# Filling a block-diagonal operand of an attention kernel by SBUF-to-SBUF transfers on SyncE instead of ScalarE copies

## The chip, the cores and the metric

The kernel runs on the 8 cores of one Trainium2 chip. Each core computes two sequences of the batch of 16 and holds all weights; the cores do not exchange data. The metric is the time of one launch in microseconds (us) of device time, taken on the slowest core; below 1% a difference counts as none here.

## What is computed

One layer on x of 16 sequences x 1024 tokens x 256 channels, float32. First linear attention in causal form, 16 heads of 16 channels:

```python
x = x + attention(layernorm(x)); x = x + ffn(layernorm(x))
# attention: q, k, v = x @ Wq.T, x @ Wk.T, x @ Wv.T; phi = elu + 1 of q and k
attn  = (phi_q . phi_k) * causal mask      # within a chunk of tokens
inter = phi_q . sum of phi_k v over the chunks before
y = (inter + attn @ v) / clip(phi_q . sum of phi_k + attn.sum, 1e-6) @ Wo.T
# ffn: xr, xk are mixes of x and x shifted by one token
out = sigmoid(xr @ W_r) * (relu(xk @ W_k)**2 @ W_v)
```

## The kernel before

**Groups.** A core's 2048 tokens are cut into 8 groups (MACROS, index m) of 256 tokens, each of two tiles (t) of 128. A tile has four chunks of 32 tokens. The program is written out by hand for each engine, and the engines are tied by semaphores alone. It is a software pipeline: in iteration i of the main loops the projections, scores and state of group i are made, together with the attention output and the first half of the feed-forward part of group i-1 and the rest of that of group i-2.

**Matrix products.** Each float32 product is made of three passes in a rounded format: every operand is split into a rounded part (hi, by a ScalarE copy) and a rest (lo, by VectorE or GpSimd: operand minus hi). by_feature (line 812) and by_token (line 821) issue twelve matmuls for each projection. turn_x, turn_keys, turn_y and turn_x2 transpose on TensorE.

**The two value operands.** The values v of a group come out of TensorE in ps_v (PSUM), tokens on the 128 partitions. values_for_state (line 402; copies on line 412) makes four ScalarE copies into v_state: copy c holds the rows up to chunk c, so that one matmul gives running sums (state_products, line 870). values_for_pairs (line 414; copies on line 419) makes sixteen ScalarE copies of 32 partitions x 128 elements into v_pair, 4 chunks times 4 slots: for a chunk c, slot s of the partitions 32s to 32s+31 holds the values of heads in slot s, and everything else is zero. A head has 17 columns (VW), the last of which is one, so that the denominator comes out of the same product. GpSimd clears the two buffers of each operand once (clear_buffers, line 338), and VectorE writes the ones once (ones_columns, line 546).

**attend(m, t)** (line 916) uses v_pair: 32 small matmuls of the masked scores with it (line 934) and up to 16 of q with the running state (line 946), all into one PSUM bank ps_y. For tile 0 it waits for all the copies into v_pair, for tile 1 it waits until VectorE's normalise (lines 623 to 637) has taken tile 0 out of that bank (yn). In the last group tile 1 has a bank of its own and waits for the state.

**The order around the change.** TensorE in iteration i: queries(i), attend(i-1, 0), ffn_keys(i-2), attend(i-1, 1), keys(i), values(i), turn_y(i-1), ffn_gate(i-2), turn_keys(i), project_out(i-1), scores and state_products of tile 0, turn_x(i+1), ffn_values(i-2), turn_x2(i-1), scores and state_products of tile 1. ScalarE: relu and exp of q, xr_hi, relu_k and two squares, relu and exp of k, yT_hi, v_state x4, k_par x2, tanh, v_pair x16, xT_hi(i+1) (round_x, line 376), x2T(i-1) in two copies (keep_x2T, line 433), xk_hi(i-1). VectorE at the end of an iteration: x2 and its statistics, probs and state of tile 0, xn2, xT_lo(i+1) (rest_x, line 584), gated(i-2) (gate, line 692), shift(i-1) (time_shift, line 667), xk(i-1) (mix, line 674), probs of tile 1; at the start of the next: xk_lo, state of tile 1, xr, yn of tile 0, phi_q. GpSimd: xr_lo, q_par, rstd, act_lo, rstd, and out_sb(i-2) = gated + x2 (residual, line 318), for which it waits for gated.

**SyncE** issues the loads of x (four buffers), of the seven weights and of the two mu vectors; then for m from 4 on: wait for x2_ready, load x of group m, wait for out_ready, store the output of group m-4 (lines 253 to 277).

Of the kernel before, what the change touches and what calls it, by code (L numbers as in the profile page):

```python
# [28 lines left out]
P = 128  # L29
HEADS = 16  # L30
# [14 lines left out]
def build(nc, x, w_q, w_k, w_v, w_o, f_r, f_k, f_v, mu_r, mu_k, out):  # L45
# [10 lines left out]
    with ctx:  # L56
# [42 lines left out]

        v_state = sb("v_state", [P, 2, TILES, CHUNKS, HEADS, VW])  # L100

        v_pair = sb("v_pair", [P, 2, CHUNKS, TILES, KB, 2, SLOTS, VW])

# [72 lines left out]
        x_in = [sem(f"x_in{n}") for n in range(4)]  # L176
        out_stored = [sem(f"out_stored{n}") for n in range(2)]


# [63 lines left out]
        CONSTS = 4 + SLOTS  # L243
        ONES = CHUNKS + SLOTS
        COPIES = CHUNKS + CHUNKS * SLOTS

# [6 lines left out]
        @block.sync  # L253
        def _(sp):

            sp.dma_start(x_sb[:, 0], x_m[0]).then_inc(x_in[0], 16)
            weights = (w_q, w_k, w_v, w_o, f_r, f_k, f_v)
            for n, w in enumerate(weights):
                if n == len(EARLY):
                    sp.dma_start(x_sb[:, 1], x_m[1]).then_inc(x_in[1], 16)  # L260
                sp.dma_start(w_nat[:, n], w.rearrange("(b p) n -> p b n", p=P)).then_inc(w_in[n], 16)
            with nc.allow_non_contiguous_dma(reason="two short vectors, once"):
                sp.dma_start(mu_r_sb[:, :], mu_r.rearrange("(b p) -> p b", p=P)).then_inc(mu_in, 16)
                sp.dma_start(mu_k_sb[:, :], mu_k.rearrange("(b p) -> p b", p=P)).then_inc(mu_in, 16)
            for m in range(2, 4):
                sp.dma_start(x_sb[:, m], x_m[m]).then_inc(x_in[m], 16)
            for m in range(4, MACROS):
                sp.wait_ge(x2_ready, m - 3)
                sp.dma_start(x_sb[:, m % 4], x_m[m]).then_inc(x_in[m % 4], 16)
                sp.wait_ge(out_ready, m - 3)  # L270
                sp.dma_start(out_m[m - 4], out_sb[:, m % 2]).then_inc(out_stored[m % 2], 16)
            for m in range(MACROS - 4, MACROS):
                sp.wait_ge(out_ready, m + 1)
                sp.dma_start(out_m[m], out_sb[:, m % 2]).then_inc(out_stored[m % 2], 16)

            for n in range(2):
                sp.wait_ge(out_stored[n], 16 * (MACROS // 2))
# [89 lines left out]
        def _(act):  # L367
# [34 lines left out]
            def values_for_state(m):  # L402

                act.wait_ge(pe_v, m + 1)
                if m < 2:
                    act.wait_ge(v_ones, ONES * (m + 1))
                else:
                    act.wait_ge(pe_y, 2 * (m - 1))
                heads = ps_v.rearrange("p t (h d) -> p t h d", d=DH)
                for c in range(CHUNKS):  # L410
                    rows = slice(0, (c + 1) * CHUNK)
                    a.activation(v_state[rows, m % 2, :, c, :, 0:DH], heads[rows], ACT.Copy).then_inc(v_ready, 1)  # L412

            def values_for_pairs(m, chunks):

                pairs = ps_v.rearrange("p t (b s r d) -> p (t b) s r d", s=SLOTS, r=2, d=DH)
                for c in chunks:
                    for slot in range(SLOTS):
                        a.activation(  # L419
                            v_pair[slot * CHUNK:(slot + 1) * CHUNK, m % 2, c].rearrange(  # L420
                                "p t b r s w -> p (t b) r s w")[:, :, :, slot, 0:DH],
                            pairs[c * CHUNK:(c + 1) * CHUNK, :, slot], ACT.Copy).then_inc(v_ready, 1)

# [56 lines left out]
            for i in range(MACROS):  # L480
# [12 lines left out]
                if i >= 2:  # L493
                    half_sigmoid(i - 2)
                values_for_pairs(i, range(CHUNKS))
                if i + 1 < MACROS:
# [17 lines left out]
        def _(dve):  # L514
# [31 lines left out]
            def ones_columns(n):  # L546

                dve.wait_ge(v_zeroed, 3 * (n + 1))
                for c in range(CHUNKS):
                    v.memset(v_state[0:(c + 1) * CHUNK, n, :, c, :, DH:VW], 1.0).then_inc(v_ones, 1)  # L550
                for slot in range(SLOTS):
                    v.memset(v_pair[slot * CHUNK:(slot + 1) * CHUNK, n, :, :, :, :, slot, DH:VW]
                             .rearrange("p c t b r w -> p (c t b r) w"), 1.0).then_inc(v_ones, 1)

# [233 lines left out]
        def _(pe):  # L788
# [81 lines left out]
            def state_products(m, t):  # L870

                n = TILES * m + t
                if t == 0:
                    pe.wait_ge(v_ready, COPIES * m + CHUNKS)
                    pe.wait_ge(k_par_ready, 2 * (m + 1))
                if n >= 1:
                    pe.wait_ge(state_ready, n)
                heads = v_state[:, m % 2, t].rearrange("p c (b g r) w -> p b g r c w", b=KB, r=2)
                fresh = n % SEQ_TILES == 0
# [36 lines left out]
            def attend(m, t):  # L916
# [3 lines left out]
                if t == 0:  # L920
                    pe.wait_ge(v_ready, COPIES * (m + 1))
                    if m >= 1:
# [5 lines left out]
                for half in range(2):  # L928
                    for blk in range(KB):
                        for low in range(2):  # L930
                            for par in range(2):
                                c, g = 2 * half + low, half * PAIRS + SLOTS * blk
                                rows = slice((2 * low + par) * CHUNK, (2 * low + par + 1) * CHUNK)
                                mm(ps_y[n][rows, g:g + SLOTS], probs[:, t, c, blk, par],  # L934
                                   v_pair[:, m % 2, c, t, blk, par],
                                   start=half == 0 and blk == 0, stop=False, skip_group_check=True)
# [41 lines left out]
            def ffn_keys(m):  # L978

                pe.wait_ge(xk_lo_ready, m + 1)  # L980
                if live(m + 1):
                    pe.wait_ge(v_ready, COPIES * (m + 2))
                else:
# [107 lines left out]
```

## Time and profile before

| | us |
|---|---|
| time, median of 3 runs | 208.75 (208.26 to 209.56) |
| the profiled execution's own time | 208.84 |
| its span, first to last instruction, core 2 (slowest) | 207.1 |
| spans of the eight cores | 205.2 to 207.1 |
| busy: PE / VectorE / ScalarE / GpSimd | 175.3 / 146.8 / 117.2 / 68.1 |

The profile is one execution, recorded on every core; the page shows the slowest core. PE is TensorE's matmuls, DVE is VectorE, ACT is ScalarE, POOL is GpSimd, SP is SyncE. The granted clock of TensorE was 0.98 to 0.99 of full speed on all cores. A row of the timeline gives start, duration, engine, line, operation, output and inputs, how many instructions are merged in it, and in brackets how long the engine had stood idle and what released it. "Issue" in the chain is time in which the engine waited for nothing that the profile shows.

### The profile page before, as it was taken

The page shows a single profiled execution, that of the slowest core. Times are in us where ns is not written, and L with a number is a line of the kernel's source. Part 1 is how long each engine was busy: PE and PEld are TensorE (multiplying, and loading weights), DVE is VectorE, ACT ScalarE, POOL GpSimd, SP SyncE. Part 2 cuts the span into 40 slices and gives each one's busy share as a digit, 9 for nine tenths or more (in the row PEclk, how much of TensorE's full clock was granted, in tenths as well). Part 3 has the DMA queues.
Part 4 walks back from the last instruction along what each step waited for, and adds up shares of the span by engine and source line. Part 5 has one row for each costly group of instructions (what it writes and reads, how often), then busy time and mean ns, then how long its engine had stood idle before and what let it go on. Part 6 is the DMA issues. An engine that isn't in the chain of part 4 may idle for free.

```text
span 207.1 us, 7692 instructions; the slowest of 8 cores (205.2 to 207.1 us)
## 1 busy us (share of the span) xinstructions
PE 175.3 (85%) x3320; PEld 157.4 (76%) x3320; DVE 146.8 (71%) x346; ACT 117.2 (57%) x295; POOL 68.1 (33%) x62
## 2 busy tenths in 40 slices
PE   0479689999999988998899979997999799788772
PEld 0269568998888878887888778886888698678761
DVE  4875994747866797579857895789668756763852
ACT  2225654279568935893489357936693759424240
POOL 3904900401072136313541345133613261205200
PEclk9999969999999999999999999999999999979999
DMA  5960000002000030002100120001000100100101
GB/s 128 234 196 0 2 3 3 3 2 57 3 0 3 3 95 13 2 3 67 41 0 5 51 59 0 3 17 41 0 3 3 54 5 3 54 0 0 55 0 51
DMA packets 6834, 6.52 MB, mean 32 GB/s; under 512 B 912, under 2 KB 6800, under 8 KB 6800
## 3 DMA queue, kind: packets, MB, share of 16 engines
q1 hardware_dynamic: 6800, 6.03, 10.2%
q8 instruction: 26, 0.43, 1.0%
q14 instruction: 8, 0.07, 0.1%
HBM read 3.93 MB, written 2.10 MB: 29 GB/s over the span
## 4 chain that ended last, share of the span: by engine, by line
ACT 31%; PE 27%; DVE 25%; issue 13%; DMA 1%; POOL 1%; DVEq 0%; ACTq 0%; POOLq 0%
ACT v_pair L419 15%; PE bank L812 11%; PE bank L821 7%; ACT v_state L412 6%; DVE xn L581 5%; DVE shift L671 3%; DVE xr L682 3%; PE bank_y L934 3%; PE bank_y L946 2%; DVE state L617 2%; ACT xT_hi L381 2%; ACT k_par L397 2%; PE bank L956 2%; DVE xk L682 2%; DVE gated L698 2%
## 5 line engine op out<-in xcount | busy, mean ns | idle before, releaser
L419 ACT ACTIVATE v_pair<-bank 32x128 f32<-32x128 f32 x128 | 35.0, 274 | 3.0
L581 DVE TENSOR_SCALAR xn<-x_sb,mv,rstd 128x256 f32<-128x256 f32 x16 | 19.2, 1241 | 10.2 <-POOL rstd L304 10.2
L304 POOL TENSOR_TENSOR rstd<-ve,minus_half 128x2 f32<-128x2 f32 x16 | 11.1, 697 | 43.6 <-DVE ve L567 43.4
L329 POOL TENSOR_TENSOR xr_lo<-xr,xr_hi 128x512 fp32r<-128x512 f32 x7 | 11.9, 1696 | 37.6 <-ACT xr_hi L449 37.6
L311 POOL TENSOR_TENSOR q_par<-phi_q,par_mask 128x1024 f32<-128x1024 f32 x8 | 15.1, 1893 | 21.5 <-DVE phi_q L595 21.5
L910 PE MATMUL bank_scores<-q_par,phi_k 32*32 32x64 f32 x1024 | 18.4, 221 | 0.1
L323 POOL TENSOR_TENSOR out_sb<-gated,x 128x512 f32<-128x512 f32 x7 | 10.9, 1562 | 21.0 <-DVE gated L698 21.0
L910 PEld LDWEIGHTS bank_scores<-q_par,phi_k 32*32 32x32 f32 x1024 | 15.7, 109 | 2.7 <-issue 1.2
L449 ACT ACTIVATE xk_hi<-xk 128x512 fp32r<-128x512 f32 x8 | 5.1, 632 | 21.8 <-DVE xk L682 21.8
L650 DVE TENSOR_TENSOR x<-x_sb,bank_y 128x512 f32<-128x512 f32 x8 | 5.5, 688 | 15.5 <-PE bank_y L821 15.5
L412 ACT ACTIVATE v_state<-bank 32x512 f32<-32x512 f32 (+3 forms) x32 | 16.1, 575 | 0.5 <-PE bank L821 0.5
L812 PE MATMUL bank<-xT_hi,w_hi 128*128 128x256 f32 x64 | 15.3, 322 | 0.8 <-DVE xT_lo L587 0.8
L812 PE MATMUL bank<-xT_hi,w_lo 128*128 128x256 f32 x64 | 13.7, 297 | 0.0
L812 PE MATMUL bank<-xT_lo,w_hi 128*128 128x256 f32 x64 | 13.7, 297 | 0.0
L388 ACT ACTIVATE k_relu<-bank 128x512 f32<-128x512 f32 x8 | 4.8, 601 | 15.5 <-PE bank L812 15.5
L934 PE MATMUL bank_y<-v_pair,probs 128*32 128x68 f32 x480 | 10.2, 225 | 3.5 <-DVE yn L633 3.5
L812 PEld LDWEIGHTS bank<-xT_hi,w_hi 128*128 128x128 f32 x64 | 10.6, 205 | 3.3 <-issue 2.3
L812 PE MATMUL bank<-xk_hi,w_hi 128*128 128x256 f32 x32 | 7.7, 325 | 5.7 <-DVE xk_lo L690 5.7
L587 DVE TENSOR_TENSOR xT_lo<-bank,xT_hi 128x512 fp32r<-128x512 f32 x8 | 5.5, 692 | 9.9 <-ACT xT_hi L381 9.9
L934 PEld LDWEIGHTS bank_y<-v_pair,probs 128*32 128x32 f32 x480 | 8.0, 109 | 5.6 <-issue 4.6
L682 DVE SCALAR_TENSOR_TENSOR xk<-shift,mu_k_sb,x2T 128x256 f32<-128x256 f32 x16 | 11.6, 764 | 0.3
L617 DVE TENSOR_TENSOR state<-bank_kv,pair_mask 128x544 f32<-128x544 f32 x16 | 11.5, 717 | 0.0
(142 smaller groups left out, 503.3 us busy)
## 6 DMA issues: line engine op xcount, KB each, us to landing
x_sb<-in_L_attn_x_dram SPq DMA_DIRECT2D x8, 256.0 KB, 2.9
out_dram<-out_sb SPq DMA_DIRECT2D x8, 256.0 KB, 2.2
w_nat<-in_L_attn_W_q_dram SPq DMA_DIRECT2D x1, 256.0 KB, 4.5
w_nat<-in_L_attn_W_k_dram SPq DMA_DIRECT2D x1, 256.0 KB, 5.8
w_nat<-in_L_attn_W_v_dram SPq DMA_DIRECT2D x1, 256.0 KB, 6.4
w_nat<-in_L_attn_W_o_dram SPq DMA_DIRECT2D x1, 256.0 KB, 6.8
w_nat<-in_L_ffn_W_r_dram SPq DMA_DIRECT2D x1, 256.0 KB, 7.8
w_nat<-in_L_ffn_W_k_dram SPq DMA_DIRECT2D x1, 256.0 KB, 8.0
```

The lines of the kernel that those rows point to most:

```text
L304: g.tensor_tensor(out[:, :], ve[:, :], minus_half[:, :], ALU.pow).then_inc(signal, 1)
L311: g.tensor_tensor(q_par[:, m % 2].rearrange("p b g r q -> p (b g) r q"), phi_q[:, :, :].rearrange("p b (g q) -> p (b g) q", q=CHUNK).unsqu ...
L329: g.tensor_tensor(lo[:, :], src[:, :], hi[:, :].bitcast(F32), ALU.subtract).then_inc(signal, 1)
L412: a.activation(v_state[rows, m % 2, :, c, :, 0:DH], heads[rows], ACT.Copy).then_inc(v_ready, 1)
L419: a.activation(v_pair[slot * CHUNK:(slot + 1) * CHUNK, m % 2, c].rearrange("p t b r s w -> p (t b) r s w")[:, :, :, slot, 0:DH], pairs[c * ...
L581: v.tensor_scalar(xn1[:, t], x_sb[:, m % 4, t], mv1[:, t, 0:1], rstd1[:, t:t + 1], ALU.subtract, ALU.mult).then_inc(xn1_ready, 1)
L617: v.tensor_tensor(state[:, n % STATES].rearrange("p b c (g w) -> p (b c) g w", g=SLOTS), ps_kv.rearrange("p b (c w) -> p (b c) w", c=CHUNK ...
L682: v.scalar_tensor_tensor(out=out[:, c], in0=shift[:, c], scalar=mu[:, c:c + 1], in1=x2T[:, m % 2, c, 0:MACRO], op0=ALU.mult, op1=ALU.add). ...
L812: last = mm(ps[:, m], w[:, n, c, m * P:(m + 1) * P], o[:, c], start=j == 0, stop=j == len(parts) - 1)
L821: last = mm(ps[:, t], o[:, c, t * P:(t + 1) * P], w[:, n, c], start=j == 0, stop=j == len(parts) - 1)
L910: last = mm(bank_scores[rows, t, at:at + 2 * CHUNK], phi_k[rows, blk, first:first + CHUNK], q_par[rows, m % 2, blk, t * CHUNKS + c].rearra ...
L934: mm(ps_y[n][rows, g:g + SLOTS], probs[:, t, c, blk, par], v_pair[:, m % 2, c, t, blk, par], start=half == 0 and blk == 0, stop=False, ski ...
```

## The change

v_pair is no longer written by ScalarE. The first v_state copy of a group is now the one that covers all 128 rows (c = 3), and as soon as it is done SyncE issues sixteen transfers from that part of v_state to v_pair, 32 partitions x 4 runs of 34 elements (136 bytes) each. The ones come along from v_state, so VectorE's memsets of ones into v_pair go. To make a run contiguous, v_pair has its slot dimension outside the parity, and v_state its chunk dimension outside the tile. Each buffer of v_pair has a semaphore, and attend of tile 0 waits for it. In SyncE's order the sixteen transfers of group m-2 stand between the load of x of group m and the store of group m-4; those of the last two groups stand ahead of the last four stores. The other waits on v_ready count only the four copies of a group now.

```diff
-        v_state = sb("v_state", [P, 2, TILES, CHUNKS, HEADS, VW])
+        v_state = sb("v_state", [P, 2, CHUNKS, TILES, HEADS, VW])
-        v_pair = sb("v_pair", [P, 2, CHUNKS, TILES, KB, 2, SLOTS, VW])
+        v_pair = sb("v_pair", [P, 2, CHUNKS, TILES, KB, SLOTS, 2, VW])
...
+        v_paired = [sem(f"v_paired{n}") for n in range(2)]
...
-        ONES = CHUNKS + SLOTS
-        COPIES = CHUNKS + CHUNKS * SLOTS
+        SPREADS = CHUNKS * SLOTS
...
+            def spread_values(m):
+
+                sp.wait_ge(v_ready, CHUNKS * m + 1)
+                if m < 2:
+                    sp.wait_ge(v_zeroed, 3 * (m + 1))
+                else:
+                    sp.wait_ge(pe_y, 2 * (m - 1))
+                for c in range(CHUNKS):
+                    heads = v_state[c * CHUNK:(c + 1) * CHUNK, m % 2, CHUNKS - 1].rearrange(
+                        "p t (b s r) w -> p (t b) s (r w)", b=KB, r=2)
+                    for slot in range(SLOTS):
+                        pairs = v_pair[slot * CHUNK:(slot + 1) * CHUNK, m % 2, c].rearrange(
+                            "p t b s r w -> p (t b) s (r w)")
+                        sp.dma_start(pairs[:, :, slot], heads[:, :, slot]).then_inc(v_paired[m % 2], 16)
+
             for m in range(2, 4):
                 sp.dma_start(x_sb[:, m], x_m[m]).then_inc(x_in[m], 16)
+            for m in range(2):
+                spread_values(m)
             for m in range(4, MACROS):
                 sp.wait_ge(x2_ready, m - 3)
                 sp.dma_start(x_sb[:, m % 4], x_m[m]).then_inc(x_in[m % 4], 16)
+                spread_values(m - 2)
                 sp.wait_ge(out_ready, m - 3)
                 sp.dma_start(out_m[m - 4], out_sb[:, m % 2]).then_inc(out_stored[m % 2], 16)
+            for m in range(MACROS - 2, MACROS):
+                spread_values(m)
...
-                    act.wait_ge(v_ones, ONES * (m + 1))
+                    act.wait_ge(v_ones, CHUNKS * (m + 1))
...
-                for c in range(CHUNKS):
+                for c in reversed(range(CHUNKS)):
                     rows = slice(0, (c + 1) * CHUNK)
-                    a.activation(v_state[rows, m % 2, :, c, :, 0:DH], heads[rows], ACT.Copy).then_inc(v_ready, 1)
-
-            def values_for_pairs(m, chunks):
-
-                pairs = ps_v.rearrange("p t (b s r d) -> p (t b) s r d", s=SLOTS, r=2, d=DH)
-                for c in chunks:
-                    for slot in range(SLOTS):
-                        a.activation(
-                            v_pair[slot * CHUNK:(slot + 1) * CHUNK, m % 2, c].rearrange(
-                                "p t b r s w -> p (t b) r s w")[:, :, :, slot, 0:DH],
-                            pairs[c * CHUNK:(c + 1) * CHUNK, :, slot], ACT.Copy).then_inc(v_ready, 1)
+                    a.activation(v_state[rows, m % 2, c, :, :, 0:DH], heads[rows], ACT.Copy).then_inc(v_ready, 1)
...
-                values_for_pairs(i, range(CHUNKS))
...
-                for slot in range(SLOTS):
-                    v.memset(v_pair[slot * CHUNK:(slot + 1) * CHUNK, n, :, :, :, :, slot, DH:VW]
-                             .rearrange("p c t b r w -> p (c t b r) w"), 1.0).then_inc(v_ones, 1)
...
-                    pe.wait_ge(v_ready, COPIES * m + CHUNKS)
+                    pe.wait_ge(v_ready, CHUNKS * (m + 1))
...
-                    pe.wait_ge(v_ready, COPIES * (m + 1))
+                    pe.wait_ge(v_paired[m % 2], 16 * SPREADS * (m // 2 + 1))
...
-                                   v_pair[:, m % 2, c, t, blk, par],
+                                   v_pair[:, m % 2, c, t, blk, :, par],
...
-                    pe.wait_ge(v_ready, COPIES * (m + 2))
+                    pe.wait_ge(v_ready, CHUNKS * (m + 2))
```

## Rows read from the trace of the kernel before

**Rows 1.** The page's chain that ended last, by line.

```profile
ACT v_pair L419 15%; PE bank L812 11%; PE bank L821 7%; ACT v_state L412 6%; DVE xn L581 5%; DVE shift L671 3%; DVE xr L682 3%; PE bank_y L934 3%; PE bank_y L946 2%; DVE state L617 2%; ACT xT_hi L381 2%; ACT k_par L397 2%; PE bank L956 2%; DVE xk L682 2%; DVE gated L698 2%
```

**Rows 2.** TensorE's timeline: first pair block of each tile 1; start us, us, engine line.

```profile
58.27 0.68 PE L934 MATMUL bank_y<-v_pair,probs 128*32 128x68 f32 x32 [0.21 <-DVE yn L633]
...
100.72 0.68 PE L934 MATMUL bank_y<-v_pair,probs 128*32 128x68 f32 x32 [0.66 <-DVE yn L633]
...
164.41 0.68 PE L934 MATMUL bank_y<-v_pair,probs 128*32 128x68 f32 x32 [0.66 <-DVE yn L633]
```

**Rows 3.** Timeline of one group; wait before a row and its releaser in brackets.

```profile
84.82 2.01 ACT L412 ACTIVATE v_state<-bank 32x512 f32<-32x512 f32 x4
...
87.73 4.75 ACT L419 ACTIVATE v_pair<-bank 32x128 f32<-32x128 f32 x16
...
92.23 0.66 PE L975 MATMUL bank<-ident,xn 128*128 128x128 f32 x4
...
92.51 0.60 ACT L381 ACTIVATE xT_hi<-bank 128x512 fp32r<-128x512 f32 x1
...
93.00 0.59 ACT L437 ACTIVATE x2T<-bank 128x512 f32<-128x512 f32 x1
...
93.14 0.69 DVE L587 TENSOR_TENSOR xT_lo<-bank,xT_hi 128x512 fp32r<-128x512 f32 x1 [0.96 <-ACT xT_hi L381]
...
93.48 0.21 ACT L441 ACTIVATE x2T<-x2T 128x2 f32<-128x2 f32 x1
...
93.75 0.68 DVE L698 SCALAR_TENSOR_TENSOR gated<-tanh_r,bank 128x512 f32<-128x512 f32 x1
...
94.34 0.69 DVE L671 TENSOR_TENSOR shift<-x2T 128x512 f32<-128x512 f32 x1
...
94.50 1.67 POOL L323 TENSOR_TENSOR out_sb<-gated,x 128x512 f32<-128x512 f32 x1 [3.44 <-DVE gated L698]
...
95.06 1.79 DVE L682 SCALAR_TENSOR_TENSOR xk<-shift,mu_k_sb,x2T 128x256 f32<-128x256 f32 x2
...
96.31 0.68 PE L934 MATMUL bank_y<-v_pair,probs 128*32 128x68 f32 x32
...
98.37 0.39 PE L812 MATMUL bank<-xk_hi,w_hi 128*128 128x256 f32 x1 [0.75 <-DVE xk_lo L690]
```

**Rows 4.** Line 682, the xk halves, whole run: duration ns min/median/max.

```profile
L682 DVE SCALAR_TENSOR_TENSOR xk<-shift,mu_k_sb,x2T x16: 470/482/1394, 53.5 to 195.5; 128x256 f32<-128x256 f32 x16
```

**Rows 5.** Timeline of the tail: last v_state and pair blocks; out_sb and shift.

```profile
169.73 2.01 ACT L412 ACTIVATE v_state<-bank 32x512 f32<-32x512 f32 x4
...
178.77 0.66 PE L934 MATMUL bank_y<-v_pair,probs 128*32 128x68 f32 x32
...
181.17 0.68 PE L934 MATMUL bank_kv<-v_pair,probs 128*32 128x68 f32 x32 [1.11 <-DVE state L617]
...
193.22 1.30 POOL L323 TENSOR_TENSOR out_sb<-gated,x 128x512 f32<-128x512 f32 x1 [1.88 <-DVE gated L698]
...
193.61 1.45 DVE L671 TENSOR_TENSOR shift<-x2T 128x512 f32<-128x512 f32 x1 [0.47 <-ACT x2T L441]
```

**Rows 6.** SyncE's timeline, three issues; DMA issues by line, KB each, us to landing.

```profile
1.79 0.47 SPq L261 DMA_DIRECT2D w_nat<-in_L_attn_W_k_dram  x1
2.31 0.47 SPq L261 DMA_DIRECT2D w_nat<-in_L_attn_W_v_dram  x1
...
5.55 0.97 SPq L263 DMA_DIRECT2D mu_r_sb<-in_L_ffn_mu_r_dram  x1
...
x_sb<-in_L_attn_x_dram SPq DMA_DIRECT2D x8, 256.0 KB, 2.9
out_dram<-out_sb SPq DMA_DIRECT2D x8, 256.0 KB, 2.2
```

**Rows 7.** SyncE's DMA queue (q1): whole run, then 70 to 100 us; packets, MB, share.

```profile
q1 hardware_dynamic: 6800, 6.03, 10.2%
...
q1 hardware_dynamic: 1088, 1.05, 11.7%
```

More of the change, by code:

```diff
@@ L549, in ones_columns @@
                 for c in range(CHUNKS):
-                    v.memset(v_state[0:(c + 1) * CHUNK, n, :, c, :, DH:VW], 1.0).then_inc(v_ones, 1)
-                for slot in range(SLOTS):
-                    v.memset(v_pair[slot * CHUNK:(slot + 1) * CHUNK, n, :, :, :, :, slot, DH:VW]
-                             .rearrange("p c t b r w -> p (c t b r) w"), 1.0).then_inc(v_ones, 1)
+                    v.memset(v_state[0:(c + 1) * CHUNK, n, c, :, :, DH:VW], 1.0).then_inc(v_ones, 1)
             def statistics(src, stats, signal):
@@ L877, in state_products @@
                     pe.wait_ge(state_ready, n)
-                heads = v_state[:, m % 2, t].rearrange("p c (b g r) w -> p b g r c w", b=KB, r=2)
+                heads = v_state[:, m % 2, :, t].rearrange("p c (b g r) w -> p b g r c w", b=KB, r=2)
                 fresh = n % SEQ_TILES == 0
```

## The prediction

> **What bounds the kernel now.** I read the chain that ended last first, by line [rows 1]: the sixteen pair copies of ScalarE (v_pair, line 419) are its largest entry, 15% of the span. That is a share of a chain, not a gain, so the next view is the order of time of TensorE's chain around the wait that recurs [rows 2]. The attend of tile 1 starts at 58.27, at 100.72 two groups on and at 164.41 three more on: (164.41 - 58.27) / 5 = 21.23 us a group, and in all but the first of them TensorE has stood 0.66 us for VectorE's yn. The kernel is a loop between engines with this period, and the question is what of the loop the copies hold up.
>
> The timeline of one group [rows 3] answers it. ScalarE is packed from 84.82 to 93.69: four v_state copies (2.01), the k_par copies and the tanh, sixteen v_pair copies (87.73 to 92.48, 4.75 us, 0.30 from start to start), then xT_hi at 92.51 and the two x2T copies. TensorE is packed over the same stretch. Only at 93 does something wait for ScalarE: VectorE, done with xn2 at 92.18, stood 0.96 us for xT_hi. From there the loop runs on VectorE: xT_lo 93.14, gated 93.75, shift 94.34, xk 95.06 (two instructions in 1.79), then xk_hi on ScalarE at 96.89, xk_lo, and ffn_keys on TensorE at 98.37, which stood 0.75 us for it; 2.35 us later comes the attend at 100.72. So of the 4.75 us of copies only their last part is in the loop.
>
> **Part 1: the copies go (gain).** TensorE's turn_x for the next group lies before ffn_values (twelve matmuls, like those of ffn_keys, which end 0.66 ahead of 100.72 and so take 1.69) and turn_x2 at 92.23, so it ends near 90.5; without the copies xT_hi is done by 91.2 and no longer late. Next in line for xT_lo is VectorE itself: xn2 ends at 92.18, and xT_lo can issue about 0.07 before that (neighbours overlap by that: xT_lo at 93.14 takes 0.69 and gated starts at 93.75). Thus xT_lo 92.10, gated 92.71, ending 93.39 (its product from TensorE ended at 92.2, before turn_x2). That is 1.04 us earlier than now. But shift needs x2T: turn_x2 ends at 92.23 + 0.66 = 92.89, the x2T copies start at 92.93 and end 0.69 later (93.00 to 93.69 today), at 93.62. So shift could start 0.70 earlier than its 94.34.
>
> There is a second condition. GpSimd adds the output (out_sb, 94.50, 1.67 us) as soon as gated is done, and the first half of xk takes 1.39 instead of 0.48 us while it runs [rows 4]: the pair ends at 96.85, where 0.88 would have ended it at 95.94. With gated done at 93.39 GpSimd starts at 93.46, now ahead of shift. The row nearest to that order is in the tail [rows 5]: out_sb at 193.22 for 1.30, shift at 193.61 took 1.45 instead of 0.69 and ended 0.54 after out_sb. So: out_sb 93.46 to 94.75, shift ends 95.29, xk from 95.33 for 0.88 to 96.21, against 96.85: **0.64 us a group**. Bounds: 0.26 if out_sb takes its 1.67 there (95.13 + 0.54 + 0.04 + 0.88 = 96.59), about 1.6 if nothing blocks (shift 93.64, xk ending 95.25). I take 0.64, since the tail row has the same two instructions in the same order. After xk the chain to the attend is unchanged (probs, state and xr follow on VectorE without a gap), so TensorE's wait before the attend moves with it.
>
> The stretch holds five times (from 58.27 to 164.41): 5 x 0.64 = 3.2 us. Before it there is no out_sb yet, and TensorE stood only 0.21 ahead of the attend at 58.27 [rows 2]; I take 0.3 for the groups before that together (ends 0 and 0.6). The eight short memsets of ones into v_pair go as well; they run in the start, in front of work of VectorE that waits for TensorE's products anyway, and I count them at nothing (at most a few tenths once, if that cover is not there). Part 1: 3.5 us.
>
> **Part 2: the transfers come (cost).** They start when the first v_state copy is done. That copy now comes first in the order and covers all 128 rows: 84.82 + 0.6 = 85.42. The data must be there at attend of tile 0, 96.31: 10.9 us. Sixteen issues on SyncE [rows 6]: the weight loads issued in 0.47, 0.52 apart, a tiny mu transfer took 0.97. Nearest is 0.47, as it has the same kind of access pattern (partitions, a few rows, a contiguous run); the mu issue came tenth, into a full queue. From issue to landing the transfers of 256 KB have 2.2 (store) and 2.9 (load); a transfer of 17 KB should be near the lower, 1.7 to 2.4. Whole: 15 x 0.51 + 2.1 = 9.8 us, 1.1 inside the 10.9. The upper end is 15 x 1.01 + 2.4 = 17.6; below 10.9 every value costs the same nothing.
>
> Do the DMA engines keep up? Each transfer is 32 x 4 = 128 runs of 136 bytes, eight to each of 16 engines and one to signal. SyncE's queue shows over the whole run 6800 packets [rows 7], which took 10.2% of 16 x 207.1, 338 us; between 70 and 100 us, where all are runs of 1 KB but 64, 1088 took 11.7% of 16 x 30, 56.2 us, so at most 55 ns each. The 23 transfers of 256 KB are 5888 packets of 1 KB; they leave 15 us to the other 912: 17 ns each, or at most 30 for the 512 of four bytes (mu) if the 400 signals (16 for each of 25 transfers) cost nothing. 136 bytes lie close to the small end, 33 ns by a straight line, at most 55: nine are 0.30, at most 0.50 us, under the 0.51 between issues. I take no backlog.
>
> If they are late by L, what does it cost? TensorE stands 0.75 + 0.66 in the rest of the group, of which 0.64 is given to the gain: some 0.75 of L is free, then it costs one for one; break-even is L = 1.4, a fill of 12.3 us, 0.68 an issue. SyncE has nothing urgent behind them: the x load of that group goes out ahead, and the store behind waits for out_sb at 94.8 anyway, when the sixteenth issue (93.6) is over; x loads behind it are for two groups on.
>
> In the last group there is less room: v_state starts at 169.73, so the pairs land at 170.3 + 9.8 = 180.1, and attend of tile 0 wants them at 178.77 [rows 5]. It runs 1.24 us (96.31 and the gap behind it: 98.37 - 0.75 - 96.31 = 1.31, less the overlap of its pipeline) and ends at 181.3, where tile 1 started at 181.17: 0.2 lost, if they land on time 0, at the upper end of the fill 7.9. I count no gain of shift there, as no xT_hi stands in front of it.
>
> TensorE reads rows 34 elements apart instead of 17, and v_state is only laid out in another order, with the same counts of elements: taken at zero. Were each of the sixteen blocks of 32 (0.68) a tenth longer, it would be 16 x 0.07 = 1.1 us; there is nothing in it to gain.
>
> **Sum.** 208.84 (the profiled execution: 207.1 span and 1.7 around it, 0.1 above the median of 208.75) - 3.5 + 0.2 = 205.5, by the median 205.4. I say **205.4**, own range 203.6 to 206.7.
>
> **The rivals.** *Slow small transfers (slower).* Place: attend of tile 0, on v_paired, in every group; price: the issues back up to the 0.97 of the mu rows, for whatever reason. Fill 17.4 us, L = 6.5, per group +6.5 - 0.75 - 0.64 = +5.1: 25 in five groups. The first two and the last have the same lateness with other slack (7.7 in the last); 6 each is my estimate: 25 + 18 = +43, **252**. It decides from 0.68 us an issue or 57 ns a packet; at 0.8 an issue (14.7 us, L = 3.8) it is +2.4 a group, 12 in five and 3 in each of the others, +21, 230. For it: no row has a 136-byte run, and many issues follow each other; against: the small packets' bound of 30 ns. The Trainium skill (DMA: Bandwidth & Descriptors, Rules for kernel authors, and Specifications) speaks for this rival: transfers under 64 KB are mostly overhead and should be merged, and runs below 512 bytes make the engine read, modify and write. With sixteen fixed costs of its 2 us laid end to end the fill would be 32 us; the rows against that are the issues of the start, which went out every 0.52 us while the first were under way.
>
> *The cover moves (no change).* xT_hi comes early, but out_sb started earlier holds shift and xk for its full 1.67, or the fill is late by 1 to 1.5: 0 to 0.26 a group, 5 x 0.26 + 0.3 = 1.6, less 0.2 in the last group, **207.3**. For it: the xk pair's 1.79 in five groups shows how fully that add blocks; against: the tail row.
>
> *Nothing blocks (faster still).* xk ends 1.6 earlier; then TensorE's own queue is next: the attend of tile 0 ends at 97.55 and ffn_keys, 1.69 long, at 99.3, so the attend of tile 1 moves by at most 1.4: five times 1.4, 0.3 and -0.2 give **201.7**. Against: both rows of this pair show blocking.
>
> **Chances.** Forecast 0.55, slow transfers 0.22, cover moves 0.17, nothing blocks 0.06. No change that a measurement of this kernel can tell is within 1%, 206.7 to 210.8. Faster by more: 0.55 + 0.06 + a little of the third, 0.62; within 1%: 0.16; slower: 0.22. Range 203.2 to 214: it leaves out most of "nothing blocks" and of the slow transfers, keeping their mild end.
>
> **What would show it.** Right: a period near 20.6 between attends of tile 1; xT_hi right after turn_x; xT_lo without a wait; gated near 92.7 and the shift lengthened by out_sb; sixteen issues 0.51 apart; no wait of TensorE for a DMA except in the last group; ScalarE 38 us less busy. Wrong: a wait of TensorE's line 934 for v_pair transfers in every group, issues of 0.7 us or more, a shift that still starts at 94.3.

## The result and the profile after

The kernel after takes 233.85 us (median of 4 runs, 232.25 to 234.66) against 209.02 (208.26 to 209.56) for the kernel before: ratio 1.118, 95% interval 1.115 to 1.121. Forecast was 205.4. In some executions of any kernel the cores of one die are granted less clock and take longer; the ratios and intervals here leave such executions out. The profiled execution took 232.25, with a span of 230.5 on core 0; the others have 222.8 to 229.9.

The chain that ended last, by engine, on the page of after. ScalarE, whose v_pair line was the largest entry before [rows 1], is all but gone from it, and SyncE's queue (SPq) is in it:

```profile
PE 52%; DVE 23%; issue 14%; SPq 5%; DMA 2%; ACT 2%; POOL 0%; DVEq 0%; POOLq 0%
```

TensorE's timeline of after, the blocks of attend's first product (line 941 now), tile 1 of groups 1 and 2, then tile 0 and tile 1 of group 3, tile 1 of group 6 and both of the last; it answers to [rows 2]:

```profile
64.65 0.69 PE L941 MATMUL bank_y<-v_pair,probs 128*32 128x68 f32 x32
...
88.06 0.69 PE L941 MATMUL bank_y<-v_pair,probs 128*32 128x68 f32 x32
...
107.50 0.69 PE L941 MATMUL bank_y<-v_pair,probs 128*32 128x68 f32 x32 [2.92 <-issue]
...
111.84 0.69 PE L941 MATMUL bank_y<-v_pair,probs 128*32 128x68 f32 x32
...
182.81 0.83 PE L941 MATMUL bank_y<-v_pair,probs 128*32 128x68 f32 x32
...
201.31 1.13 PE L941 MATMUL bank_y<-v_pair,probs 128*32 128x68 f32 x32 [3.81 <-issue]
...
203.48 1.14 PE L941 MATMUL bank_kv<-v_pair,probs 128*32 128x68 f32 x32
```

The wait has moved from tile 1 to tile 0. The profile names no releaser for it ("issue"), but the landings in the trace do: the last of the sixteen transfers had landed 0.09 to 0.14 us ahead of the attend of tile 0, in all eight groups of all eight cores. Where the 23.4 us between the spans (230.5 - 207.1) lie: up to the attend at 64.65 (58.27 before) 6.4, in the five groups to 182.81 (118.2 against 106.1) 12.0, behind that 5.0. The period of a group is 23.6 us.

The timeline of group 3 in after, beside [rows 3]:

```profile
93.39 2.02 ACT L433 ACTIVATE v_state<-bank 128x512 f32<-128x512 f32 x4
...
94.01 12.17 SPq L279 DMA_DIRECT2D v_pair<-v_state  x16
...
98.64 0.60 ACT L402 ACTIVATE xT_hi<-bank 128x512 fp32r<-128x512 f32 x1 [2.22 <-PE bank L844]
...
100.30 0.69 DVE L594 TENSOR_TENSOR xT_lo<-bank,xT_hi 128x512 fp32r<-128x512 f32 x1
100.45 0.66 PE L982 MATMUL bank<-ident,xn 128*128 128x128 f32 x4 [0.43 <-DVE xn L671]
100.90 0.69 DVE L705 SCALAR_TENSOR_TENSOR gated<-tanh_r,bank 128x512 f32<-128x512 f32 x1
...
101.67 1.28 POOL L344 TENSOR_TENSOR out_sb<-gated,x 128x512 f32<-128x512 f32 x1 [2.75 <-DVE gated L705]
101.87 1.63 DVE L678 TENSOR_TENSOR shift<-x2T 128x512 f32<-128x512 f32 x1 [0.28 <-ACT x2T L452]
...
103.53 0.88 DVE L689 SCALAR_TENSOR_TENSOR xk<-shift,mu_k_sb,x2T 128x256 f32<-128x256 f32 x2
```

Part 1 of the prediction is there as written: xT_hi waits for TensorE and no longer for ScalarE's copies, xT_lo starts without a wait, out_sb starts ahead of shift and shift takes 1.63. Part 2 is not: the first issue starts at 94.01, right behind the first v_state copy (93.39 + 0.6), the sixteenth ends at 106.2, and attend begins at 107.50. The fill, from the first issue to that attend, took 13.5 us, against the 10.9 that were there. The transfers' group, by SyncE's line (duration of an issue, then issue to landing):

```profile
L279 SPq DMA_DIRECT2D v_pair<-v_state x128: 585/602/2243, 23.0 to 199.4; - x128
...
DMA to landing us min/median/max: 1.8/1.9/3.7
```

So an issue is 0.60 (0.645 from start to start), and in most groups one or two are much longer: in this one 1.86 and 0.88. 15 x 0.645 is 9.7, the two long ones add 1.5, a gap of 0.4 without an issue (97.82 to 98.25) the next, the last landing 1.9: 13.5, as the row says.

A second thing came with the wait. TensorE stood still for 2.9 us ahead of 107.50, and soon after it had started again it was granted less clock (windows of after: us, busy of PE, PEld, DVE, ACT, POOL, granted clock, DMA share, GB/s):

```profile
107.50:109.30 1.80, 1.80 (x49) 1.57 (x49) 0.00 (x0) 0.46 (x1) 1.19 (x1) 0.66 0.81 236
109.30:111.90 2.60, 2.60 (x16) 2.46 (x20) 2.41 (x10) 0.00 (x0) 1.03 (x2) 0.58 0.06 20
111.90:118.00 6.10, 6.10 (x90) 5.93 (x90) 4.62 (x8) 4.15 (x8) 2.93 (x3) 1.00 0.01 3
```

0.58 is a stretch mostly at 1.2 GHz, the lower of the two levels (1.00 is 2.4 GHz); the waits of 0.75 and 0.66 before had left the clock at 1.00 over the five groups. In the chain of after (start, us) the state block and ffn_keys stand at the lower level, and their next counterparts at the full one:

```profile
108.19 1.10 PE bank_y L953 x16
109.29 2.62 PE bank L819 x12
...
112.53 0.63 PE bank_y L953 x16
113.16 1.62 PE bank L819 x12
```

That is 0.47 + 1.00 = 1.5 us a group, right in the stretch in which the slack was counted.

### The profile page after: what moved, and what is told of

It is laid out like the page before. It is cut to its first block, busy times and chain, and to the rows that moved or that the text cites. A ratio compares the mean times of both kernels' runs of the same rounds, so it can differ in the third digit from the quotient of the medians.

```text
span 230.5 us, 7692 instructions; the slowest of 8 cores (222.8 to 230.5 us)
## 1 busy us (share of the span) xinstructions
PE 183.9 (80%) x3320; PEld 167.0 (72%) x3320; DVE 151.3 (66%) x338; ACT 84.4 (37%) x167; POOL 64.0 (28%) x62
## 3 DMA queue, kind: packets, MB, share of 16 engines
HBM read 3.93 MB, written 2.10 MB: 26 GB/s over the span
## 4 chain that ended last, share of the span: by engine, by line
PE 52%; DVE 23%; issue 14%; SPq 5%; DMA 2%; ACT 2%; POOL 0%; DVEq 0%; POOLq 0%
PE bank L819 18%; PE bank L828 11%; PE bank_y L953 5%; PE bank_y L828 5%; SPq L279 5%; PE bank_y L941 5%; DVE shift L678 5%; DVE stats L565 3%; PE bank L982 2%; DVE xn L588 2%; DVE xn L671 2%; DVE x L657 2%; DVE probs L611 2%; PE bank L963 2%; DVE state L624 2%
## 5 line engine op out<-in xcount | busy, mean ns | idle before, releaser
L941 PE MATMUL bank_y<-v_pair,probs 128*32 128x68 f32 x480 | 11.5, 241 | 24.7 <-issue 22.9
L350 POOL TENSOR_TENSOR xr_lo<-xr,xr_hi 128x512 fp32r<-128x512 f32 x7 | 8.9, 1270 | 46.0 <-ACT xr_hi L460 46.0
L634 DVE TENSOR_SCALAR den<-bank_y 128x16 f32<-128x16 f32 x15 | 2.6, 173 | 27.0 <-PE bank_y L953 27.0
L433 ACT ACTIVATE v_state<-bank 128x512 f32<-128x512 f32 (+3 forms) x32 | 16.1, 592 | 0.4 <-PE bank L828 0.4
L465 ACT ACTIVATE relu_k<-bank 128x512 f32<-128x512 f32 x8 | 4.8, 599 | 29.5 <-PE bank L819 29.5
L678 DVE TENSOR_TENSOR shift<-x2T 128x512 f32<-128x512 f32 x8 | 11.3, 1412 | 3.6 <-ACT x2T L452 3.6
L344 POOL TENSOR_TENSOR out_sb<-gated,x 128x512 f32<-128x512 f32 x7 | 9.0, 1280 | 15.9 <-DVE gated L705 15.9
L953 PE MATMUL bank_y<-state,q_par 128*64 128x68 f32 x232 | 13.0, 265 | 0.0
L611 DVE TENSOR_TENSOR probs<-bank_scores,causal 128x512 f32<-128x512 f32 x16 | 11.0, 689 | 2.1 <-PE bank_scores L917 1.8
L819 PE MATMUL bank<-xk_hi,w_hi 128*128 128x256 f32 x32 | 10.6, 429 | 1.8 <-DVE xk_lo L697 1.8
```

What stands on the lines that cost most here:

```text
L433: a.activation(v_state[rows, m % 2, c, :, :, 0:DH], heads[rows], ACT.Copy).then_inc(v_ready, 1)
L611: v.tensor_tensor(probs[:, t].rearrange("p c b r q -> p (c b r) q"), bank_scores[:, t].rearrange("p (g q) -> p g q", q=CHUNK), causal[:, : ...
L678: v.tensor_tensor(shift[:, :], x2T[:, b, :, 1:1 + MACRO], x2T[:, b, :, 0:MACRO], ALU.subtract).then_inc(shift_ready, 1)
L819: last = mm(ps[:, m], w[:, n, c, m * P:(m + 1) * P], o[:, c], start=j == 0, stop=j == len(parts) - 1)
L941: mm(ps_y[n][rows, g:g + SLOTS], probs[:, t, c, blk, par], v_pair[:, m % 2, c, t, blk, :, par], start=half == 0 and blk == 0, stop=False, ...
L953: last = mm(ps_y[n][2 * low * CHUNK:2 * (low + 1) * CHUNK, g:g + SLOTS], q_par[:, m % 2, blk, t * CHUNKS + c].rearrange("p r q -> p (r q)" ...
```

## The experiments

Theory: the copies' removal gives what Part 1 says; the fill of v_pair, bound by SyncE's issues, is late in every group; the clock adds to it. Rivals: the DMA engines, which move the data, bind and not the issues; the transfers disturb other work; the removal gives nothing.

**Only the first two groups filled.**

```diff
-                spread_values(m - 2)
...
-            for m in range(MACROS - 2, MACROS):
-                spread_values(m)
...
-                    pe.wait_ge(v_paired[m % 2], 16 * SPREADS * (m // 2 + 1))
+                    pe.wait_ge(v_paired[m % 2], 16 * SPREADS)
```

> The kernel after, with the transfers of groups 0 and 1 only; from group 2 on attend multiplies with the values of those two groups, so the values of the later groups are left out of the products within a chunk. Theory (the late fill of v_pair and what the wait does to TensorE's clock is the whole loss, and the removal of the copies is worth what the prediction said): no TensorE wait for v_pair from group 2 on, granted clock 0.98 again, period between attends of tile 1 near 20.6 us. The first two groups and their waits stay (some 3 us in all), the last group's wait goes: 206 to 210 us. Rival (the removal of ScalarE's copies gives nothing, another wait takes their place): period 21.2, 210 to 213. Rival (the stride of v_pair's rows or the new layout slows TensorE): blocks of line 941 at full clock above 0.69 us and a period above 21.5.

Measured 211.2 us, 1.011 times before (1.007 to 1.014), a little above the expected interval and inside that of the first rival, so the period has to decide between them. TensorE's timeline, tile 1 of groups 1, 2 and 6:

```profile
64.20 1.03 PE L938 MATMUL bank_y<-v_pair,probs 128*32 128x68 f32 x32
...
84.38 0.70 PE L938 MATMUL bank_y<-v_pair,probs 128*32 128x68 f32 x32 [0.66 <-DVE yn L637]
...
166.91 0.70 PE L938 MATMUL bank_y<-v_pair,probs 128*32 128x68 f32 x32 [0.66 <-DVE yn L637]
```

(166.91 - 84.38) / 4 = 20.63 us a group, 20.54 in the last ones, against 21.23: Part 1 is worth 0.6 to 0.7 a group, and the rival that it gives nothing falls. The first two groups, still filled late, hold the attend at 64.20 (58.27 before), 5.9 instead of the 3 that I expected from them; that puts the total above before. The block of line 938 is 0.69 to 0.70 at the full clock, against 0.68 before: the new stride costs 0.02 a block at most.

**The same, with transfers into a spare buffer.** As above, but from group 2 on the transfers go to a buffer that nobody reads and count on a semaphore of their own

```diff
-                        pairs = v_pair[slot * CHUNK:(slot + 1) * CHUNK, m % 2, c].rearrange(
+                        pairs = (v_pair if m < 2 else v_spare)[slot * CHUNK:(slot + 1) * CHUNK, m % 2, c].rearrange(
```

> As the kernel with transfers for groups 0 and 1 only, but the sixteen transfers of every later group are issued as in the kernel after, into a spare buffer that nobody reads (the values of groups 2 to 7 are again left out of the products within a chunk). Theory (the transfers cost only by being waited for): within 1 us of the run without them, issues still 0.60 us each with one longer one a group. Rival (the transfers slow TensorE, VectorE or the fetch of instructions by sharing memory or queues): the period is longer than in that run by 0.5 us or more.

Measured 210.6 us, ratio 1.008 (1.005 to 1.011), 0.6 below the run without them, and the two intervals overlap. Transfers that nobody waits for cost nothing that can be measured; the loss is the wait.

**TensorE kept at work while it waits.** Twenty matmuls whose result nobody reads stand ahead of the wait:

```diff
+                    for k in range(20):
+                        mm(bank_y[:, 256:512], w_hi[:, WQ, k % 2, 0:P], w_hi[:, WQ, k % 2], start=True, stop=True,
+                           skip_group_check=True)
                     pe.wait_ge(v_paired[m % 2], 16 * SPREADS * (m // 2 + 1))
```

> The kernel after with 20 matmuls of 128x256 on unused data, into a part of the bank that is not read, ahead of attend's wait for the transfers, so that TensorE works while it waits. Theory (the wait of 2.9 us drops the clock to half, and ffn_keys takes 2.62 instead of 1.62 us and the state block 1.10 instead of 0.62 for it): both blocks return to the short times, the granted clock to 0.98, and a group gains 1.0 to 1.4 us, 223 to 227 us in all. Rival (the clock follows something else, or the stretch after the wait is bound by VectorE's yn anyway): the same 233 or more.

Measured 228.5 us (227.7 to 230.0), ratio 1.095 (1.091 to 1.100): about 5 below the kernel after, somewhat less than expected (223 to 227). TensorE's timeline of its slowest core, tile 1 of group 2, then both of group 3 and both of group 5:

```profile
86.22 0.69 PE L944 MATMUL bank_y<-v_pair,probs 128*32 128x68 f32 x32
...
106.07 0.70 PE L944 MATMUL bank_y<-v_pair,probs 128*32 128x68 f32 x32 [0.95 <-DMA v_pair<-v_state]
...
108.94 0.69 PE L944 MATMUL bank_y<-v_pair,probs 128*32 128x68 f32 x32
...
152.03 0.69 PE L944 MATMUL bank_y<-v_pair,probs 128*32 128x68 f32 x32 [1.84 <-DMA v_pair<-v_state]
...
155.96 1.12 PE L944 MATMUL bank_y<-v_pair,probs 128*32 128x68 f32 x32
```

From tile 0 to tile 1 it is 2.87 us in group 3, against 4.34 in after (107.50 to 111.84): the clock's 1.5 us. The group takes 22.72. In group 5, where 1.84 us of wait were left, it is 3.93, and the block at 155.96 takes 1.12: the 1.5 are back. So the clock is a real part, about 5 us of the whole by this run, in which it still fell in the last three groups; the late fill itself is the larger part.

**How many transfers.** Eight, four and twelve ScalarE copies beside eight, twelve and four transfers; the chunks go out in reverse order, and the rest of the diff is the copies' own semaphore and their ones:

```diff
+        COPIED = 8
-        SPREADS = CHUNKS * SLOTS
+        SPREADS = CHUNKS * SLOTS - COPIED
...
+                        if c * SLOTS + slot < COPIED:
+                            continue
                         sp.dma_start(pairs[:, :, slot], heads[:, :, slot]).then_inc(v_paired[m % 2], 16)
...
+                for k in range(COPIED):
+                    c, slot = k // SLOTS, k % SLOTS
+                    a.activation(v_pair[...], pairs[c * CHUNK:(c + 1) * CHUNK, :, slot], ACT.Copy).then_inc(v_copied, 1)
```

> Eight of the sixteen (chunks 2 and 3) by transfers, eight (chunks 0 and 1) by ScalarE copies as in the kernel before. Theory (the fill is bound by the issues on SyncE, 0.64 us each plus one of about 1.2 us more, and then 1.9 to land; only the last microsecond of the copies was in the loop): fill 7 to 8.3 us against the 10.9 that are there, ScalarE reaches xT_hi 2.4 us earlier, no wait for v_pair except perhaps none at all, period 20.6, total 204.5 to 206.5, faster than both kernels. Rival (DMA engines or landing bind, not the issues): fill above 11 us and a wait at line 941. Rival (the copies' removal gives nothing): 208 to 210.

> Twelve transfers and four ScalarE copies (chunk 0). Theory (the fill is the number of issues times 0.64, one longer issue of about 1.2 more, and 1.9 to land, against 10.9 of room in a group and 0.75 of slack behind it): fill 9.0 to 10.2 us, no lasting wait at attend of tile 0 except in the last group, period 20.5, 204.8 to 206.5. Rival (the wait grows in proportion to the number of transfers from the first on): halfway between eight transfers (205.0) and sixteen (233.9), 215 or more.

> Four transfers and twelve ScalarE copies. Theory (only the last 1.0 us of the copies was in the loop, since VectorE stood 0.96 us for xT_hi): four copies fewer, 1.2 us, are enough; period 20.5 to 20.6, 204.8 to 205.6, the same as with eight. Rival (the gain is in proportion to ScalarE's time freed): a quarter of the copies gone gives half of what eight gave, 207.

| transfers / copies | us | ratio to before, interval |
|---|---|---|
| 16 / 0 (after) | 233.85 | 1.118 (1.115 to 1.121) |
| 12 / 4 | 208.8 (207.4 to 209.9, the 6 of 10 runs in the ratio) | 0.998 (0.995 to 1.002) |
| 8 / 8 | 204.97 | 0.981 (0.980 to 0.982) |
| 4 / 12 | 205.37 | 0.982 (0.980 to 0.985) |

Four copies fewer give as much as eight (205.4 and 205.0): only the last microsecond of ScalarE's stretch was in the loop. The version with eight is faster than both kernels. Its timeline, all engines:

```profile
83.70 2.01 ACT L437 ACTIVATE v_state<-bank 128x512 f32<-128x512 f32 x4
...
84.33 5.11 SPq L283 DMA_DIRECT2D v_pair<-v_state  x8
...
86.61 2.34 ACT L444 ACTIVATE v_pair<-bank 32x128 f32<-32x128 f32 x8
...
92.32 1.28 POOL L348 TENSOR_TENSOR out_sb<-gated,x 128x512 f32<-128x512 f32 x1 [2.38 <-DVE gated L724]
92.52 1.63 DVE L697 TENSOR_TENSOR shift<-x2T 128x512 f32<-128x512 f32 x1 [0.28 <-ACT x2T L466]
...
95.16 0.69 PE L961 MATMUL bank_y<-v_pair,probs 128*32 128x68 f32 x32
...
98.92 0.69 PE L961 MATMUL bank_y<-v_pair,probs 128*32 128x68 f32 x32 [0.66 <-DVE yn L659]
```

The eight land near 91, four microseconds before 95.16. Tile 1 stood at 78.38 a group earlier: 20.54. With twelve the expectation (204.8 to 206.5) was missed. The issues of ordinary length fit (11 x 0.645 + 1.9 = 9.0), but the long ones differ from group to group: the twelve took 8.43 us in one and 11.23 in another. TensorE stood 1.6 to 2.3 us ahead of the attend of tile 0 in four groups. Not all of that is issues: the landings differ too. In the group of the attend at 97.44 the last issue, of 0.60, started at 93.20 and landed 4.1 us later, 0.1 ahead of the attend. Rows of SyncE and TensorE, and the landings of SyncE's line over the run:

```profile
64.61 8.43 SPq L283 DMA_DIRECT2D v_pair<-v_state  x12
...
97.44 0.69 PE L961 MATMUL bank_y<-v_pair,probs 128*32 128x68 f32 x32 [1.74 <-issue]
...
106.25 11.23 SPq L283 DMA_DIRECT2D v_pair<-v_state  x12
...
DMA to landing us min/median/max: 1.8/1.9/4.2
```

**Two issuing engines.** SyncE issues chunks 2 and 3, ScalarE the others, where its copies stood:

```diff
-                for c in range(CHUNKS):
+                for c in range(CHUNKS // 2, CHUNKS):
...
+                for c in range(CHUNKS // 2):
+                    for slot in range(SLOTS):
+                        act.dma_start(pairs[:, :, slot], heads[:, :, slot]).then_inc(v_paired[m % 2], 16)
```

> Sixteen transfers, eight issued by SyncE (chunks 2 and 3) and eight by ScalarE (chunks 0 and 1) where its copies stood. Theory (the issuing engine pays 0.6 us an issue, the DMA engines are idle most of the time): SyncE's part lands in time; ScalarE pays 8 x 0.6 = 4.8 us, as much as the sixteen copies of the kernel before, and xT_hi is late again by 0.5 to 1 us: 207 to 211, no wait for transfers of more than 1 us. Rival (the DMA engines or a generator shared by the queues bind): issues above 1 us on both engines and a wait as in the kernel after, 225 or more.

Measured 221.98 us (220.8 to 223.0), ratio 1.061 (1.056 to 1.066): both expectations missed, the theory's mechanism held. ScalarE's timeline (ACTq: its issues; the first started at 95.31), and its line over the run:

```profile
95.93 6.79 ACTq L444 DMA_DIRECT2D v_pair<-v_state  x7
102.82 0.60 ACT L402 ACTIVATE xT_hi<-bank 128x512 fp32r<-128x512 f32 x1 [6.43 <-issue]
...
L444 ACTq DMA_DIRECT2D v_pair<-v_state x64: 592/641/3171, 27.7 to 190.5; - x64
```

SyncE's eight took 7.14 beside them, 2.58 of it in one long issue, and its median issue stayed 0.60; ScalarE's was 0.64. So neither queue was slowed by the other to 1 us an issue, as the rival had it. But ScalarE was held 7.4 us by eight issues, long ones among them, where the expectation had 4.8 and the sixteen copies took 4.75. So xT_hi came later than before, and from the second group on attend of tile 1 waited for yn. Eight copies cost 2.34.

**What an issue is paid by.** Two runs a partition instead of four; one contiguous run; 128 partitions instead of 32:

```diff
-                        sp.dma_start(pairs[:, :, slot], heads[:, :, slot])
+                        sp.dma_start(pairs[:, 0:KB, slot], heads[:, 0:KB, slot])
```

> Sixteen transfers a group as in the kernel after, but each with two runs of 136 bytes a partition instead of four (only tile 0's values are sent; tile 1's are left out of the products within a chunk). Theory A (an issue costs by the rows a partition that the issuer has to walk, 0.47 for two as in the loads of x, 0.60 for four): issues of 0.47 to 0.50, fill 2 us shorter, period near 22, 215 to 223. Theory B (an issue between SBUF and SBUF or of 32 partitions costs 0.60 whatever its rows): 0.60 and about 233.

```diff
-                        sp.dma_start(pairs[:, :, slot], heads[:, :, slot])
+                        sp.dma_start(flat_out[:, 136 * slot:136 * slot + 136], flat_in[:, 136 * slot:136 * slot + 136])
```

> Sixteen transfers a group with the bytes of the kernel after, but each as one contiguous run of 544 bytes a partition (so v_pair holds other values than the block-diagonal ones). With two runs a partition instead of four an issue stayed at 0.60. Theory B (the issue is paid by the transfer, not by its runs): 0.60 again, and about 230 to 234 us, as the fill is 10 to 12 us of issues whatever the runs. Theory A' (a run of at least 512 bytes is cheaper to issue): 0.50 or less and 225 or less.

```diff
-                        sp.dma_start(pairs[:, :, slot], heads[:, :, slot])
+                        sp.dma_start(wide_out[:, :, slot], wide_in[:, :, slot])
```

> Sixteen transfers a group, each over all 128 partitions with four runs of 136 bytes (four times the bytes of the kernel after; partition to the same partition, so v_pair holds other values than the block-diagonal ones). If the issue of 0.60 belongs to transfers over 32 partitions, where loads and stores over 128 take 0.47, these issues take 0.47 to 0.50, and with 33 packets an engine at 23 ns, 0.76 us, the DMA engines bind instead. If it belongs to transfers whose two ends are both in SBUF, 0.60 and the same drain of 0.76 or more: the fill is 14 us or more in both, total above 234.

SyncE's line in each (issue, ns, min/median/max), and the wide one's DMA queue over its run (packets, MB, share of 16 engines):

```profile
L279 SPq DMA_DIRECT2D v_pair<-v_state x128: 585/597/2092, 22.1 to 197.0; - x128
```

```profile
L281 SPq DMA_DIRECT2D v_pair<-v_state x128: 507/591/2278, 22.3 to 194.7; - x128
```

```profile
L281 SPq DMA_DIRECT2D v_pair<-v_state x128: 594/627/2630, 22.1 to 214.7; - x128
...
q1 hardware_dynamic: 74384, 14.95, 33.0%
```

229.9 and 227.4 us (one run each; theory B had about 233, and 230 to 234) and 248.4 (three). Median issues of 597, 591 and 627 ns: half the runs, a quarter of the runs or four times the bytes change it by 5% at most. Theory A fell in both forms; the price goes with the transfer, and 128 partitions don't bring it to 0.47 either. Nor is it the place in the kernel: amid the groups before and after issue a load behind a store in 0.47. That leaves that both ends lie in SBUF, which was not varied by itself. The neighbour pays as well: a store right behind the sixteen took 0.59 (82.41 and 106.22 in after). The DMA engines do not bind even with four times the bytes: 0.33 x 16 x 246.6 us over 74,384 packets, those of 1 KB included, is 17.5 ns each, 33 of them at most 0.58 us, less than the 0.65 of an issue; here too the expectation of 0.76 was too high.

**Out_sb held back until xk is done**, on top of the version with eight transfers:

```diff
                 pool.wait_ge(gated_ready, m + 1)
+                pool.wait_ge(xk_ready, 2 * (m + 2))
```

> The version with eight transfers, and GpSimd's out_sb waits for xk instead of starting ahead of shift. Theory (what is left of the gain sits in the block between out_sb and shift: shift took 1.63 instead of 0.69): shift 0.69, xk done 0.9 us earlier, TensorE then bound by its own queue and by VectorE's later work beside out_sb: period 19.7 to 20.3, 200.5 to 204. Rival (the block only moves to the next VectorE instructions with operands in SBUF, xk_lo and xr): 204.5 to 205.5, no change.

Measured 204.1 us, ratio 0.976 (0.972 to 0.979) and 0.9 below the version with eight (204.97): just above the expected 200.5 to 204, and the fastest version here. Its timeline:

```profile
93.05 0.69 DVE L698 TENSOR_TENSOR shift<-x2T 128x512 f32<-128x512 f32 x1 [0.28 <-ACT x2T L467]
...
94.81 1.29 POOL L349 TENSOR_TENSOR out_sb<-gated,x 128x512 f32<-128x512 f32 x1 [4.34 <-DVE xk L709]
95.43 1.21 DVE L717 TENSOR_TENSOR xk_lo<-xk,xk_hi 128x512 fp32r<-128x512 f32 x1 [0.17 <-ACT xk_hi L475]
```

Shift is back to 0.69, and xk_lo takes 1.21 instead of 0.69: both accounts were partly right: of the 0.94 that shift had lost, about half moved on. The period is 20.12.

## Why the prediction was wrong, step by step

**The removal (Part 1) held.** The chain xn2, xT_lo, gated, out_sb, shift came as written, with shift at 1.63 where the forecast had 1.65 (93.64 to 95.29). Forecast 0.64 a group and 0.3 before; with the fill in time (eight transfers) it is 21.23 - 20.54 = 0.69 a group, and 57.89 instead of 58.27 at the start of the stretch. Five times 0.69 and the 0.38 are 3.8 of the 3.9 us that this version gains. The rule of the Trainium skill that bears on this block, "Whoever issues first gets the shared pair for the whole instruction" (SBUF — State Buffer, Who interferes with whom; said there of a VectorE in its two-port mode; the same section has a VectorE instruction with two inputs in SBUF contend with a GpSimd one that reads SBUF), agrees with the rows: out_sb first, shift ends 0.55 after it (102.95 and 103.50 in after); out_sb later, xk_lo pays.

**The step that failed is the fill in Part 2**, "15 x 0.51 + 2.1 = 9.8 us". It failed in two terms. The price of an issue, "Nearest is 0.47, as it has the same kind of access pattern", was read off loads from HBM at the start. An issue from SBUF to SBUF is 0.60, 0.645 with the gap, whatever its runs; 15 x (0.645 - 0.51) is 2.0 of the fill. By itself that would have cost nothing: 15 x 0.645 + 1.9 = 11.6 is late by 0.7, and the forecast's own slack is 0.75. The second term was put at nothing: the long issues, one or two a group, which add 1.5 to 2.0 us in each of the five groups. They carry the fill past the break-even of 12.3 us. Before has no series of issues in mid-kernel from which they could have been read; but then a room of 1.1 us is little for all that was not known. In the group shown: 9.8 + 2.0 + 1.5, 0.4 for the gap without an issue, less 0.2 for a landing of 1.9 instead of 2.1, is 13.5.

The step on the DMA engines held: 33 ns a packet taken, at most 55. From 94 to 98 in after, where all packets are of 136 bytes or a signal's four, the queue has

```profile
q1 hardware_dynamic: 683, 0.08, 13.4%
```

which is 13.4% of 16 x 4 us over 683, 12.6 ns each.

**The step on slack held only with the clock kept**: "some 0.75 of L is free, then it costs one for one". In the run in which TensorE works while it waits the fill of the group shown took 13.9 us (first issue at 92.17, attend at 106.07), so L is 3.0, and the step gives 21.23 - 0.64 + 2.25 = 22.8; measured 22.72. In after L = 13.5 - 10.9 = 2.6 gives 22.4, and the group took 23.8 (88.06 to 111.84). The rest is the clock, 1.5 us of longer work behind the wait. No term of the forecast had it.

**The rival had it.** The slow small transfers at 0.8 an issue stood at 230, with chance 0.22 in all, place, sign and point of decision (0.68 us from issue to issue; with the long ones the mean was 12.17 / 16 = 0.76, without them 0.645). Its reason by the Trainium skill, as the prediction cites it, that small runs or fixed costs laid end to end hold the transfers up, is not what happened: the engines worked 16 to 17% of the time while the sixteen were out, and the issues went out every 0.645 us while each took 1.9 to land. That its sum for 0.8 an issue, 230, comes near the 233.85 is in part luck: it has no clock in it, and a longer fill in its place. And the range, up to 214, was cut where the rival began. What was wrong in the weighing: 1.1 us of room on a sum of 16 equal terms stood against an uncertainty of 0.1 us a term, which is 1.6.

The first two groups, for which the forecast had no term of the fill, cost 6.4 us up to 64.65; their attends of tile 0 waited 1.77 and 3.74. The last group lost as forecast in kind, not in size (0.2 forecast; attend of tile 0 waited 3.81, and 5.0 us were lost behind 182.81).

**Open:** why an issue becomes long. The trace shows what it goes with. While the issue of 1.86 us was under way (103.03 to 104.89) a queue that loads instructions moved one packet of 16 KB; from 94 to 98, without a long issue, there was none. From 102.9 to 105:

```profile
q8 instruction: 1, 0.02, 4.5%
```

4.5% of 16 x 2.1 us is 1.5 us for that packet. Over the eight cores of after all 103 issues above 0.9 us overlap such a packet, by 0.5 us or more, and the longer the overlap the longer the issue; of the 921 shorter ones 67 overlap one by over 0.2 us. That the packet holds the issue up, and whose instructions it brings, is not shown: no run separated them.

## What to carry to other kernels

Before work is handed to a queue as many transfers, multiply the count by the issue's price in the row of the same kind of transfer, both ends of memory the same, and if no such row exists take a measurement before the sum; here the issuing engine was slow, not the bytes. Leave room for issues and landings that are longer than the median: they decided here. Ask how much of the relieved engine's time is in the loop: here the last microsecond of 4.75, so four transfers gave what eight gave, and sixteen lost twelve per cent. A wait of TensorE that grows from under one to three microseconds has to be priced with the lower clock behind it.

## What the runs showed of the hardware

- An issue of a transfer between SBUF and SBUF held SyncE for 0.60 us and ScalarE for 0.64 (medians), the loads of the weights 0.47. From issue to landing it took 1.9 us in the median, up to 3.7 in after and 4.2 in the version with twelve.
- One or two of the sixteen issues in most groups took 0.9 to 2.2 us (slowest core of after); all above 0.9 overlapped a packet on a queue for instructions.
- A packet of 136 bytes took the DMA engines about 13 ns, beside at most 55 for one of 1 KB, so by these rows a byte cost some 1.7 times as much in the small ones. The Trainium skill says that transfers from SBUF to SBUF do not suffer from small descriptors as those of HBM do (DMA: Bandwidth & Descriptors, Why small descriptors are slow); no run here moved packets of this size to or from HBM, so these rows do not test it.
- Eight issues held ScalarE 7.4 us, where eight copies of the same data took 2.34.
- After 2.9 us in which TensorE did no work its granted clock averaged 0.66 over the next 1.8 us and 0.58 over the 2.6 us behind them, and twelve matmuls took 2.62 instead of 1.62. Waits of 0.66 and 0.75 in before left it at 1.00.
